# Second layer of a graph network: four steps' sums collected in one PSUM strip before they are added

## What was changed

A group's four products go into one PSUM strip of four node tiles (two banks), that begins at the node tile of the group's first step. Two strips take turns. TensorE first clears both banks of the strip with a product of ones and zeros in bfloat16, then lets the four products add to the quarter that each step's node tile has in the strip, and closes each bank with a product eight columns wide that adds zero. VectorE adds the whole strip to four node tiles of the accumulator in one operation. The semaphores count groups in place of steps; TensorE loads eight more table values for two groups, VectorE five in place of eight.

```diff
             def mark(at):
-                dve.wait_ge(summed, at.g * GROUP + GROUP)
+                dve.wait_ge(summed, at.g + 1)
                 one_hot(dve, k, onehot[at.q % 2], at.g).then_inc(onehot_ready, 1)
...
-            def step_group(at, j):
-                for s in range(GROUP):
-                    st = at.g * GROUP + s
-                    dve.wait_ge(summed, st + 1 + R)
-                    dve.wait_ge(stepped, st + GROUP)
-                    to = k.acc[:, bass.ds(j[s], 1), :].rearrange("p o w -> p (o w)")
-                    dve.tensor_tensor(to, to, k.psum[:, s, 0:D], ALU.add).then_inc(stepped, 1)
+            def sum_group(at, j):
+                dve.wait_ge(summed, at.g + 1 + 2)
+                dve.wait_ge(stepped, at.g + 2)
+                to = k.acc[:, bass.ds(j, GROUP), :]
+                dve.tensor_tensor(to, to, parts[:, at.q % 2 * GROUP:at.q % 2 * GROUP + GROUP, :], ALU.add
+                                  ).then_inc(stepped, 1)
...
                     if q % 2 == 0:
                         m = load_indices(nc, pe, slot_at, at.g * GROUP, 2 * GROUP, RING_TILES - 1)
+                        to = load_indices(nc, pe, part_at, at.g * GROUP, 2 * GROUP, 2 * GROUP - 1)
+                    pe.wait_ge(stepped, at.g + 1)
+                    banks = [k.psum[:, 2 * (q % 2) + n, :] for n in range(2)]
+                    for bank in banks:
+                        pe.matmul(bank, k.ones16[:], zero16[:], start=True, stop=False)
                     if at.has_tiles:
                         pe.wait_ge(msg_ready, at.g + 1 + RING)
                     pe.wait_ge(onehot_ready, at.g + 1 + 2)
                     for s in range(GROUP):
-                        pe.wait_ge(stepped, at.g * GROUP + s + 1)
-                        pe.matmul(k.psum[:, s, 0:D], onehot[q % 2][:, s, :],
-                                  rows[:, bass.ds(m[q % 2 * GROUP + s], 1), :].rearrange("p o d -> p (o d)"),
-                                  start=True, stop=True).then_inc(summed, 1)
+                        st = q % 2 * GROUP + s
+                        pe.matmul(parts[:, bass.ds(to[st], 1), :].rearrange("p o d -> p (o d)"), onehot[q % 2][:, s, :],
+                                  rows[:, bass.ds(m[st], 1), :].rearrange("p o d -> p (o d)"), start=False, stop=False)
+                    for bank in banks:
+                        ins = pe.matmul(bank[:, 0:8], k.ones16[:], zero16[:, 0:8], start=False, stop=True)
+                    ins.then_inc(summed, 1)
```

More of the change, by code:

```diff
@@ L1136, in gin_edges @@
         sem = ctx.enter_context(semaphores(nc))
-        R = 2 * GROUP
         tile_src = sb("g_tile_src", [P, TILE_COLS], I32)
@@ L1143, in gin_edges @@
         onehot = [sb(f"g_onehot{b}", [P, GROUP, P]) for b in range(2)]
-        turns, slot_at = sb("g_turns", [1, STEPS]), sb("g_slot_at", [1, STEPS], I32)
+        turns = sb("g_turns", [1, STEPS])
+        slot_at, part_at, base_at = (sb(f"g_{n}", [1, STEPS], I32) for n in ("slot_at", "part_at", "base_at"))
+        zero16 = sb("g_zero16", [1, 2 * D], BF16)
         gathered = [sem(f"g_gathered{q}") for q in range(ROUND)]
@@ L1151, in gin_edges @@
         block = ctx.enter_context(nc.Block())
+        parts = k.psum[:].rearrange("p b (t d) -> p (b t) d", d=D)
         def walk(eng):
@@ L1196, in gather @@
                     pool.wait_ge(idx_ready, t * BATCHES + n // BATCH + 1)
-                wait_if_any(pool, summed, (g - 2 * ROUND + STALE + 1) * GROUP + R)
+                wait_if_any(pool, summed, g - 2 * ROUND + STALE + 1 + 2)
                 pool.sem_inc(passed, 1)
@@ L1249, in _ @@
             dve.sem_inc(added, 2)
-            dve.sem_inc(stepped, GROUP)
+            dve.sem_inc(stepped, 2)
             dve.sem_inc(onehot_ready, 2)
@@ L1258, in _ @@
                                      op0=ALU.mult, op1=ALU.add).then_inc(slots_ready, 1)
+            by_group = lambda t: t[:].rearrange("o (g s) -> o g s", s=GROUP)
+            ch.tick(dve.memset(zero16[:], 0.0))
+            ch.then(dve.tensor_scalar(by_group(base_at), by_group(k.step_j)[:, :, 0:1].to_broadcast([1, GROUPS, GROUP]),
+                                      float(NT - GROUP), None, ALU.min))
+            ch.then(dve.tensor_tensor(part_at[:], k.step_j[:], base_at[:], ALU.subtract))
+            odd = part_at[:].rearrange("o (g b s) -> o g b s", b=2, s=GROUP)[:, :, 1, :]
+            dve.tensor_scalar(odd, odd, float(GROUP), None, ALU.add).then_inc(slots_ready, 1)
             def mark(at):
-                dve.wait_ge(summed, at.g * GROUP + GROUP)
+                dve.wait_ge(summed, at.g + 1)
                 one_hot(dve, k, onehot[at.q % 2], at.g).then_inc(onehot_ready, 1)
@@ L1288, in _ @@
                     if q % 2 == 0:
-                        j = load_indices(nc, dve, k.step_j, Group(r, h, q).g * GROUP, 2 * GROUP, NODE_TILES - 1)
-                    step_group(Group(r, h, q), j[q % 2 * GROUP:])
+                        j = load_indices(nc, dve, base_at, Group(r, h, q).g * GROUP, GROUP + 1, NT - GROUP)
+                    sum_group(Group(r, h, q), j[q % 2 * GROUP])
         @block.tensor
         def _(pe):
-            pe.sem_inc(summed, R)
-            pe.wait_ge(slots_ready, 1)
+            pe.sem_inc(summed, 2)
+            pe.wait_ge(slots_ready, 2)
             for r, h in walk(pe):
```

## What the kernel has to compute

```python
def _L1_gnn_ref(x, edge_index, edge_attr, W1, b1, W2, b2, gamma, beta):
    N = x.shape[0]
    src, dst = (edge_index[0], edge_index[1])
    msg = jax.nn.relu(x[src] + edge_attr)          # 100000 x 256
    aggr = jax.ops.segment_sum(msg, dst, num_segments=N)
    z = x + aggr
    h = jax.nn.relu(z @ W1 + b1) @ W2 + b2
    return _layernorm(x + jax.nn.relu(h), gamma, beta)
```

## The kernel as it stood

| what | value |
|---|---|
| time, median of 3 runs | 6502.33 us (6499.54 to 6507.79) |
| span of the profiled execution | 6898.0 us |
| VectorE busy over the span | 4207.2 us (61%) |
| TensorE busy over the span | 4580.7 us (66%) |
| GpSimd busy over the span | 4137.4 us (60%) |
| second layer's products, first to last start | 1703.5 to 2916.4 us |
| second layer's gathers, first to last start | 1689.5 to 2858.3 us |
| granted TensorE clock, 2300 to 2500 us | 0.71 of full speed |

### Profiler output for the unedited kernel

How to read it: one execution, slowest core, us unless ns; L and a number is a source line. 1 busy time by engine, 2 the same in 40 slices (tenths; PEclk the granted TensorE clock), 3 DMA queues, 4 the chain that set the end, 5 groups by cost and what they waited for, 6 DMA issues and landing times. The chain is left out here.

```text
span 6898.0 us, 99476 instructions
## 1 busy us (share of the span) xinstructions
PE 4580.7 (66%) x17620; PEld 3435.1 (50%) x17621; DVE 4207.2 (61%) x10350; ACT 2924.2 (42%) x8245; POOL 4137.4 (60%) x3730
## 2 busy tenths in 40 slices
PE   7366666660455555586777777775567777777799
PEld 5234344430233333375666666664455555555688
DVE  4366666677455555684444444445589988988554
ACT  0133233335233333252222222222278988888543
POOL 1666666632666666326888888883367777777110
PEclk9566666675676766797766777777888988988899
DMA  6344444424555555316888888886556656666110
GB/s 202 106 109 110 110 109 109 110 75 153 161 180 176 173 172 176 119 63 119 132 131 131 132 131 131 132 131 183 178 161 187 187 177 185 188 180 185 41 33 28
DMA packets 704342, 947.56 MB, mean 137 GB/s; under 512 B 99439, under 2 KB 560847, under 8 KB 704176
## 3 DMA queue, kind: packets, MB, share of 16 engines
q0 software_dynamic: 277808, 587.53, 37.0%
q1 hardware_dynamic: 406928, 338.53, 17.1%
q10 hardware_dynamic: 19440, 19.79, 0.8%
HBM read 756.06 MB, written 189.40 MB: 137 GB/s over the span
## 5 line engine op out<-in xcount | busy, mean ns | idle before, releaser
L1712 POOL DMA_INDIRECT gcn<-c_update,c_target x832 | 1300.0, 1563 | 271.5 <-issue 231.9
L1308 PE MATMUL psum<-g_rows,g_onehot 128*128 x1664 | 635.5, 532 | 745.8 <-issue 240.9
L664 POOL DMA_INDIRECT e_rows<-hrow,e_idx x832 | 822.3, 988 | 463.2 <-issue 236.9
L2078 POOL DMA_INDIRECT s_rows<-kv,s_idx x832 | 798.3, 960 | 372.0 <-issue 224.5
L1200 POOL DMA_INDIRECT g_rows<-x,g_idx x784 | 765.2, 976 | 414.7 <-issue 222.2
L1308 PEld LDWEIGHTS psum<-g_rows,g_onehot 128*128 128x128 f32 x1664 | 396.7, 260 | 984.5 <-issue 928.2
L727 PE MATMUL psum<-e_rows,e_onehot 128*128 128x265 f32 x1664 | 668.9, 559 | 275.0 <-issue 112.2
L2181 PE MATMUL psum<-queries_sums,s_spread 128*128 x1664 | 518.3, 466 | 249.4 <-issue 148.4
L727 PEld LDWEIGHTS psum<-e_rows,e_onehot 128*128 128x128 f32 x1664 | 403.6, 266 | 478.4 <-DVE acc L821 191.3
L1276 DVE TENSOR_TENSOR acc<-acc,psum 128x256 f32 x832 | 349.4, 420 | 439.6 <-issue 189.1
L1664 PE MATMUL psum<-support,c_mix 128*128 x1664 | 610.1, 531 | 0.0
(11 more groups left out here) (360 smaller groups left out, 9315.4 us busy)
## 6 DMA issues: line engine op xcount, KB each, us to landing
g_attr<-in_edge_attr SPq DMA_DIRECT2D x196, 512.0 KB
c_srow<-rows_src SPq DMA_DIRECT2D x208, 256.0 KB
e_drow<-rows_dloc SPq DMA_DIRECT2D x208, 128.0 KB
c_feat<-in_edge_feat SPq DMA_DIRECT2D x832, 32.0 KB
s_drow<-rows_dloc SPq DMA_DIRECT2D x208, 128.0 KB
n_sums<-gcn SPq DMA_DIRECT2D x100, 256.0 KB
e_rows<-hrow,e_idx POOLq DMA_INDIRECT x832
edge_rows<-c_edge_rows SPq DMA_DIRECT2D x208, 64.0 KB
```

Of the source, the lines that this page charges most:

```text
L664: pool.indirect_dma_start(rows[u][:, s, 0:D + H], None, k.hrow, bass.IndirectOffsetOnAxis(ap=idx[u][:, s:s + 1], axis=0)).then_inc(gathere ...
L1308: pe.matmul(k.psum[:, s, 0:D], onehot[q % 2][:, s, :], rows[:, bass.ds(m[q % 2 * GROUP + s], 1), :].rearrange("p o d -> p (o d)"), start=T ...
L1712: pool.indirect_dma_start(k.gcn[a], bass.IndirectOffsetOnAxis(ap=target[q][:, a:a + 1], axis=0), update[q][:, a, :], None, compute_op=ALU. ...
L2078: pool.indirect_dma_start(rows[at.u][:, st, 0:2 * D], None, k.kv, bass.IndirectOffsetOnAxis(ap=idx[at.u][:, st:st + 1], axis=0)).then_inc( ...
```

## Expected

VectorE was taken to bind the second layer's edge pass above the gathers' 980 us floor; of its some 240 us gain at most 189 us could show, and TensorE's extra work left about 85 us: 6502 to 6417 us, 8 in 10 6310-6520.

## Timing with the edit

New time over old: 0.9936, so faster.

The changed kernel takes 6461.03 us (median of 4 runs, 6458.04 to 6464.45) against 6504.03 us for the kernel before (4 runs): ratio 0.9936, 95% interval 0.9922 to 0.995. It is 43 us faster, where 85 us were forecast (6502 to 6417 us).

A forecast was written before the change was run, and what follows sets the result against it.

The forecast's parts named there:

- the side: Whole kernel: faster than before by over 0.2%, chance 0.74; within 0.2% 0.09, slower by over 0.2% 0.17.
- The consumers hold the gathers back, and VectorE binds among them.: Second layer's edge pass: gathers wait on their consumers, VectorE binding; it gains some 240 us, at most 189 us showing.
- One add of the strip takes what a row add takes, 1.22 us: 95 us of VectorE's time saved.: VectorE, second layer: one 128x1024 add replaces four of 0.42 us, 349 to about 254 us, 95 us less.
- The 149 us of waits: VectorE, second layer: issue and remote gaps of 298 us fall by about half, 149 us, with three adds in four gone.
- TensorE gains at most about 200 us of clears and closings, into idle time.: TensorE, second layer: two clears and two closings add at most 1 us a group, about 200 us into 746 us idle.
- The forecast way to a slower kernel: Second layer: TensorE binds at the slow clock, 1352 us against 1227 us, giving 6627 us; slower by over 0.2% had 0.17.
- 0.5 us a group for more register loads: TensorE, second layer, in the slower case: register loads add 0.5 us to 6.0 us a group, making 6.5 us.
- the 0.38 us that the forecast gave for a product record at the fast clock: TensorE clears: each costs at most one float32 product record, 0.38 us at the fast clock, 0.60 us at the slow one.
- The floor is 784 gathers at 0.95 + 0.30 = 1.25 us, 980 us.: GpSimd, second layer's edge pass: 784 gathers at 0.95 us with 0.30 us between them set a floor of 980 us.

## Afterwards

### Why the prediction was right on the side and wrong on the cause and the size

It forecast 6417 us, 85 us less than the kernel before; 43 us came. The side was right by luck: the mechanism forecast for it was not the one at work.

**The main cause.** GpSimd's gathers set the pace of the layer's edge pass before and after the change, and a gather instruction takes longer when it begins while VectorE is making one-hots: up to 1.47 us in place of 0.95 us. Before the change the one-hots followed four chained adds of 2.11 us and often fell on a gather's start; after it they follow one add of 1.22 us and mostly fall between two starts. The kernel before was traced a second time for this, in an execution with a span of 6508.7 us. There GpSimd's 784 gathers took 789.6 us, and 754.2 us after the change, with the same idle time between them (249.2 and 249.6 us): 35.4 us, and the stretch from the first gather to the last product became shorter by the same 35.4 us. The granted TensorE clock of the stretch hardly differs, 0.74 before and 0.75 after. The other 8 us of the 43 us between the medians were not located; timed runs of the kernel before alone lie between 6484.7 and 6510.6 us. Four kernels beside that of before show that the place is what counts:

| kernel | time, us | ratio to before | GpSimd busy in gathers, us | gathers of 1.01 us or more | first gather to last product, us |
|---|---|---|---|---|---|
| before (time: first four runs; the rest: second trace) | 6504.03 | 1 | 789.6 | 114 | 1070.2 |
| before, one-hots ahead of the four adds | 6463.28 | 0.9946 (0.993 to 0.9963) | 750.0 | 5 | 1030.7 |
| changed | 6461.03 | 0.9936 (0.9922 to 0.995) | 754.2 | 21 | 1034.8 |
| changed, one more add of 128x768 | 6495.8 | 0.9993 (0.9983 to 1.0003) | 781.5 | 111 | 1060.1 |
| changed, two more adds of 128x576 | 6473.23 | 0.9955 (0.9939 to 0.9972) | 752.6 | 7 | 1035.9 |

Each ratio is taken to runs of the kernel before made along with that kernel: medians of 6504.03 us for the changed kernel, 6498.01 us for the exchanged one-hots and 6502.73 us for the last two. Exchanging the one-hots with the four adds in the kernel before, with all its work kept, gives the change's gain. An extra add in the changed kernel that puts the one-hots back over a gather's start takes 25.3 of the 35.4 us in the stretch away, and nearly all of the gain by the whole time, of which 7.9 us lie ahead of the stretch. Still more extra work, which carries the one-hots on to the next gap, brings the stretch back to 1035.9 us.

**"The consumers hold the gathers back, and VectorE binds among them."** This is the step that failed. It was read from an execution of 6898.0 us, with 440 us of idle time before VectorE's accumulator adds, 105 us of GpSimd waiting for sums, and row adds that waited only 9.7 us for transfers. The same kernel in an execution of 6508.7 us shows 100 us before the adds, no GpSimd wait for sums beyond its usual 0.30 us gaps, and row adds that wait 259.8 us for gathered rows. VectorE had room before the change. The span of 6898.0 us beside the timed 6502 us should have stopped the reading.

**"One add of the strip takes what a row add takes, 1.22 us: 95 us of VectorE's time saved."** Right as a size: 253.1 us in place of 348.9 us. The 149 us of waits that were to go with it were mis-sized: in the second trace the accumulator adds have 100.5 us of idle time before them in all, and 48.9 us are left after the change, so 52 us went. All of it is off the path: VectorE's waiting for gathered rows grew from 259.8 to 370.2 us.

**"TensorE gains at most about 200 us of clears and closings, into idle time."** Right: 150.4 + 42.4 = 193 us, and TensorE still waits 267 us for the relu. It is off the path too, so nothing had to be deducted from the gain for it. The forecast way to a slower kernel, TensorE as the bound with 1352 us, was far off: after the change TensorE is busy for 753 us of the 1035 us. Its 0.5 us a group for more register loads is a term that no run shows: behind the first clear, the clears have idle time before them in eight places only, 4.6 us together. And the 0.38 us that the forecast gave for a product record at the fast clock came from a stretch whose granted clock was 0.64 of full speed, so not from the fast level alone.

**"The floor is 784 gathers at 0.95 + 0.30 = 1.25 us, 980 us."** This holds best of all: 754.2 us of gathers and 238.3 us between them after the change, and from the last gather's start to the last product's 43 us. But the prediction took each gather's 0.95 us as fixed and looked for waits around it. The mean was 976 ns in its own row, and the 0.02 us above 0.95 us were left unread; in the second trace the mean is 1007 ns, and 784 times the excess over the median of 0.953 us is 42 us. That term, put at nothing, is where the gain lay.

### What to carry to other kernels

Compare the span of a profiled execution with the timed runs before any of its waits is priced, and take another trace if they differ by several per cent. When an engine issues without a pause, look at the length of its own instructions: a mean well above the median points to time lost inside some of them, and the timeline says what ran on the other engines when the slow ones began. An operation with slack can still cost time by where it falls, and then moving it can be worth as much as rewriting the work around it: here two exchanged statements brought the gain of the whole change.

### What the runs showed of the hardware

In the second trace of the kernel before (span 6508.7 us), 137 gathers began 0.04 us or more after the start of a one-hot operation and more than 0.13 us before its end. Every one of them ended 0.82 to 0.84 us after the one-hots did, whatever its start: as if it had stood at a point some 0.12 us into its 0.95 us (an estimate, 0.953 less 0.83) until VectorE was done. Together they lost 40.3 us against 0.953 us each; after the change 23 such gathers lost 4.2 us.

The other order shows a much smaller effect. One-hots that began while a gather was under way took 0.685 us on average in the second trace, the others 0.686 us, and those gathers took the usual 0.95 us. Only where the two begin nearly together are the one-hots the ones held up: in all seven traces, every one-hot operation that began between 0.035 us before and 0.028 us after a gather ended 0.72 us after the gather's start and took 0.69 to 0.76 us, while the gather kept its 0.95 us.

VectorE's adds from PSUM held no gather up: in the second trace 234 gathers began during accumulator adds and 147 during row adds of 1.23 us, longer than the one-hots, and none took more than 0.96 us.

The one-hot operation compares two tensors in SBUF, while the adds have one operand in PSUM. The Trainium skill, "SBUF — State Buffer", section "Who interferes with whom", says that a VectorE instruction with two SBUF inputs contends with a GpSimd instruction that reads SBUF, through a shared read interface. A gather reads its row numbers from SBUF, and the trace agrees: the 137 gathers took 1.25 us on average against 0.95 us. The section "SBUF: two separate sides" of that page of the Trainium skill says that whichever of the two starts first gets the shared ports for its whole instruction. For one-hots that start first the trace agrees; for a gather that starts first the measurement bounds the rule, as one-hots that began more than 0.03 us after a gather's start were not held up (0.685 us). That two SBUF inputs are what counts was not tested, as no run gave the one-hots an operand in PSUM. The first gathers of the layer fit it, three of which began during VectorE's operations on tables of 1x832, also with two SBUF inputs, and took 1.75 to 1.80 us in the second trace; but in the changed kernel two gathers that began during operations with one SBUF input or none took 1.45 and 1.75 us, with further VectorE operations right behind.

The same loss is still there in the first layer of the changed kernel: 63 of its 832 gathers began during one-hots and took 1.27 us on average in place of 0.953 us, some 20 us together.

Four adds of 128x256 from PSUM took 2.11 us with a wait for the one before at each and 1.41 us without, and one add of the same 128x1024 elements took 1.22 us: of the 0.89 us that VectorE saved on a group, 0.70 us go with the waits and signals and 0.19 us with the merging.
